# Key and query lengths summed in the decay bank and applied by GpSimd

## The edit

The raw keys and queries are transposed straight from PSUM. Their squares are summed by two matmuls into unused rows of the bank that holds alpha's and beta's projections, `dt_bias` is added there by a matmul with one row, and one transpose brings all to the scan's layout. 1/length is then computed on 128 and 64 columns a partition, the key's length goes into beta (once for the value, twice for the product with alpha), and GpSimd multiplies the query by its factor. |z| moves from VectorE to ScalarE. Slots and steps are set anew.

```diff
 PREP_SLOT = dict(
     xn=16,
-    ab_scan=24, z=25, minus_z=26, minus_abs_z=27, z_pos=29, v_scan=28, u_plus_2=33, u_rec=34, beta_den=35, minus_beta=36,
-    s=37, s2=38, h15=39, h13=41, h11=42, h9=43, k_unit=44, h7=45, h5=46, h3=47, k_scan=48, log1p=49, dt=50,
-    decay_log=51, gate_log=52, q_unit=56, q_scan=60)
+    xn=16, v_scan=22, k_scan=24, q_scan=28, ab_scan=32, z_pos=33, u_plus_2=36, u_rec=37, beta_den=38, minus_beta=39,
+    s=40, s2=41, h15=42, h13=43, h11=44, h9=45, h7=46, h5=47, h3=48, log1p=49, dt=50, decay_log=51, gate_log=52)
-PREP_ACT_STEP = dict(xT=0, x_sq=1, x_log=2, x_rinv=3, k_sq=5, q_sq=6, u=7, beta_exp=7, k_relu=8, k_log=9, k_rinv=10,
-                     gate_abs=10, gate_exp=11, q_relu=11, gate_ln=12, q_log=12, q_rinv=13, alpha=13, gate_sig=14, gate_rows=15)
+PREP_ACT_STEP = dict(xT=0, x_sq=1, x_log=2, x_rinv=3, k_sq=5, q_sq=6, z_abs=8, u=8, beta_exp=8, n_relu=9, n_log=9,
+                     k_rinv=9, q_rinv=9, gate_abs=10, gate_exp=11, gate_ln=12, alpha=13, gate_sig=14, gate_rows=15)
-PREP_POOL_STEP = dict(beta_v=11, minus_alpha_beta=14, k_scaled=14, gate=15)
+PREP_POOL_STEP = dict(beta_k=11, beta_kk=11, beta_v=12, q_scaled=13, minus_alpha_beta=14, k_scaled=14, gate=15)
-PREP_PE = ["xT", "xc", "var", "ab", "v", "k", "q", "g", "k_norm", "q_norm"]
+PREP_PE = ["xT", "xc", "var", "v", "k", "q", "ab", "g"]
...
+            pool.memset(dt_row[:, :], 0.0).then_inc(consts, 1)
+            pool.memset(ones_row[:, :], 1.0).then_inc(consts, 1)
+            pool.memset(pick_k[:, :], 0.0).then_inc(consts, 1)
+            pool.memset(pick_q[:, :], 0.0).then_inc(consts, 1)
...
+                elif name == "beta_k":
+                    pool.wait_ge(prep_dve, prep_at(PREP, c, "minus_beta"))
+                    pool.wait_ge(prep_act, prep_at(PREP_ACT, c, "q_rinv"))
+                    ins = g.tensor_tensor(bk[:, :, :], mbeta[:, :, :], krinv[:, :, :], ALU.mult)
+                elif name == "beta_kk":
+                    pool.wait_ge(prep_pool, prep_at(PREP_POOL, c, "beta_k"))
+                    ins = g.tensor_tensor(bkk[:, :, :], bk[:, :, :], krinv[:, :, :], ALU.mult)
+                elif name == "q_scaled":
+                    pool.wait_ge(prep_dve, prep_at(PREP, c, "q_scan"))
+                    ins = g.tensor_tensor(qS[p][:, :].rearrange("p (th i) -> p th i", i=D),
+                                          qR[:, :].rearrange("p (th i) -> p th i", i=D),
+                                          qrinv[:, :, :].rearrange("p t h -> p (t h)").unsqueeze(2)
+                                          .to_broadcast([P, TC * HL, D]), ALU.mult)
...
-                nc.tensor.matmul(ps_t[:, :], wab[:, :], xn[:, :], start=True, stop=True).then_inc(prep_pe, 1)
-                if c == 0:
...
-            def k_norm(i, p):
+            def decays_and_norms(i, p):
                 c = 2 * i + p
+                nc.tensor.matmul(ps_t[:, :], wab[:, :], xn[:, :], start=True, stop=False)
+                nc.tensor.matmul(ps_t[:, :], dt_row[:, :], ones_row[:, :], start=False, stop=False)
                 pe.wait_ge(prep_act, prep_at(PREP_ACT, c, "k_sq"))
-                pe.wait_ge(prep_dve, prep_at(PREP, c, "v_scan"))
-                nc.tensor.matmul(ps_n[:, :], head_ones[:, :], ksq[:, :], start=True, stop=True).then_inc(prep_pe, 1)
...
+                nc.tensor.matmul(ps_t[:, :], pick_k[:, :], ksq[:, :], start=False, stop=False)
+                pe.wait_ge(prep_act, prep_at(PREP_ACT, c, "q_sq"))
+                nc.tensor.matmul(ps_t[:, :], pick_q[:, :], qsq[:, :], start=False, stop=True).then_inc(prep_pe, 1)
...
+                elif name == "n_relu":
+                    need(prep_dve, PREP, "ab_scan")
+                    ins = nc.scalar.activation(sums[:, :, :], aview[:, :, 2 * HL:4 * HL], ACT.Relu, bias=minus_floor[:, :])
+                elif name == "n_log":
+                    need(prep_act, PREP_ACT, "n_relu")
+                    ins = nc.scalar.activation(slog[:, :, :], sums[:, :, :], ACT.Ln, scale=float(2 ** LOG_SHIFT), bias=floor[:, :])
...
-                elif name == "k_unit":
-                    act_did("k_rinv")
-                    ins = v.tensor_tensor(kE[:, :], ps_k[:, :], krinv[:, :], ALU.mult)
                 elif name == "k_scan":
-                    need("k_unit")
-                    ins = v.transpose(kS[p][:, :], kE[:, :])
-                elif name == "q_unit":
-                    act_did("q_rinv")
-                    ins = v.tensor_tensor(qE[:, :], ps_q[:, :], qrinv[:, :], ALU.mult)
+                    act_did("k_sq")
+                    ins = v.transpose(kS[p][:, :], ps_k[:, :])
                 elif name == "q_scan":
-                    need("q_unit")
...
-                    ins = v.transpose(qS[p][:, :], qE[:, :])
+                    act_did("q_sq")
+                    ins = v.transpose(qR[:, :], ps_q[:, :])
```

More of the change, by code:

```diff
@@ L33 @@
 PREP_SLOT = dict(
-    xn=16,
-    ab_scan=24, z=25, minus_z=26, minus_abs_z=27, z_pos=29, v_scan=28, u_plus_2=33, u_rec=34, beta_den=35, minus_beta=36,
-    s=37, s2=38, h15=39, h13=41, h11=42, h9=43, k_unit=44, h7=45, h5=46, h3=47, k_scan=48, log1p=49, dt=50,
-    decay_log=51, gate_log=52, q_unit=56, q_scan=60)
+    xn=16, v_scan=22, k_scan=24, q_scan=28, ab_scan=32, z_pos=33, u_plus_2=36, u_rec=37, beta_den=38, minus_beta=39,
+    s=40, s2=41, h15=42, h13=43, h11=44, h9=45, h7=46, h5=47, h3=48, log1p=49, dt=50, decay_log=51, gate_log=52)
 PREP = sorted(PREP_SLOT, key=PREP_SLOT.get)
@@ L119, in scan @@
         rmsw = sb("rmsw", [P, 1])
-        dt_bias = sb("dt_bias", [P, HL])
+        dt_row = sb("dt_row", [1, P])
+        ones_row = sb("ones_row", [1, W])
+        pick_k = sb("pick_k", [P, P])
+        pick_q = sb("pick_q", [P, P])
         a_log = sb("a_log", [P, HL])
@@ L130, in scan @@
         xT, xsq, xlog, xrinv, xn = (sb(n, [P, W]) for n in ("xT", "xsq", "xlog", "xrinv", "xn"))
-        ksq, qsq, klog, qlog, krinv, qrinv, kE, qE, aS = (
-            sb(n, [P, W]) for n in ("ksq", "qsq", "klog", "qlog", "krinv", "qrinv", "kE", "qE", "aS"))
+        ksq, qsq, aS, qR = (sb(n, [P, W]) for n in ("ksq", "qsq", "aS", "qR"))
+        sums, slog = (sb(n, [P, TC, 2 * HL]) for n in ("sums", "slog"))
+        krinv, qrinv, bk, bkk = (sb(n, [P, TC, HL]) for n in ("krinv", "qrinv", "bk", "bkk"))
         vS = sb("vS", [P, W])
@@ L136, in scan @@
         kabS = [sb(f"kabS{p}", [P, W]) for p in range(2)]
-        (z, nab, u, u2, s1, s2, zp, dlog, eb, eb1, mbeta) = (
-            sb(n, [P, TC, HL]) for n in ("z", "nab", "u", "u2", "s1", "s2", "zp", "dlog", "eb", "eb1", "mbeta"))
+        (zabs, u, u2, s1, s2, zp, dlog, eb, eb1, mbeta) = (
+            sb(n, [P, TC, HL]) for n in ("zabs", "u", "u2", "s1", "s2", "zp", "dlog", "eb", "eb1", "mbeta"))
         def held(at):
@@ L145, in scan @@
         poly, polyb, urec = (held(HL * D + SD + n * TC * HL) for n in range(3))
-        nz, dtt = urec, polyb
+        dtt = polyb
         alpha, mab = ([sb(f"{n}{p}", [P, TC, HL]) for p in range(2)] for n in ("alpha", "mab"))
@@ L163, in scan @@
         wv_negated = sem("wv_negated")
+        picked = sem("picked")
         x_in = [sem(f"x_in{p}") for p in range(2)]
@@ L230, in _ @@
             load(0, 0)
-            sp.wait_ge(consts, 1)
+            sp.wait_ge(consts, 14)
             wabv = wab[:, :].rearrange("p (g r) -> p g r", g=HG)
@@ L234, in _ @@
             sp.dma_start(wabv[:, :, HL:2 * HL], A["Wbeta"].rearrange("e (g r) -> e g r", g=HG)).then_inc(weights, 16)
+            sp.dma_start(dt_row[0:1, :].rearrange("o (g r) -> o g r", g=HG)[:, :, 0:HL],
+                         A["dt_bias"].rearrange("(o g h) -> o g h", o=1, g=HG)).then_inc(weights, 16)
             for dst, src in ((wk, "Wk"), (wq, "Wq"), (wv, "Wv"), (wg, "Wgate")):
@@ L281, in prep @@
                     ins = g.tensor_tensor(gE[p][:, :], gR[:, :], gsig[:, :], ALU.mult)
+                elif name == "beta_k":
[11 more added lines that the diff above has]
+                                          .to_broadcast([P, TC * HL, D]), ALU.mult)
                 elif name == "beta_v":
-                    pool.wait_ge(prep_dve, prep_at(PREP, c, "minus_beta"))
+                    pool.wait_ge(prep_pool, prep_at(PREP_POOL, c, "beta_k"))
                     ins = g.tensor_tensor(prod[p][:, :, :, D].rearrange("p t (h i) -> p (t h) i", i=D),
                                           vS[:, :].rearrange("p (th i) -> p th i", i=D),
-                                          mbeta[:, :, :].rearrange("p t h -> p (t h)").unsqueeze(2)
+                                          bk[:, :, :].rearrange("p t h -> p (t h)").unsqueeze(2)
                                           .to_broadcast([P, TC * HL, D]), ALU.mult)
@@ L290, in prep @@
                     pool.wait_ge(prep_act, prep_at(PREP_ACT, c, "alpha"))
-                    ins = g.tensor_tensor(mab[p][:, :, :], alpha[p][:, :, :], mbeta[:, :, :], ALU.mult)
+                    pool.wait_ge(prep_pool, prep_at(PREP_POOL, c, "beta_kk"))
```

(88 more changed lines are left out.)

## What the kernel has to compute

```python
q = (x @ Wq).reshape(b, s, H, D)
k = (x @ Wk).reshape(b, s, H, D)
v = (x @ Wv).reshape(b, s, H, D)
q = _l2norm(q) / math.sqrt(D)      # t / max(sqrt(sum(t*t)), 1e-12)
k = _l2norm(k)
dt = jax.nn.softplus(x @ Walpha + dt_bias)
alpha = jnp.exp(-jnp.exp(A_log) * dt)
beta = jax.nn.sigmoid(x @ Wbeta)

def step(state, inp):
    q_t, k_t, v_t, a_t, b_t = inp
    state = a_t[..., None, None] * state
    stored = jnp.einsum('bhij,bhj->bhi', state, k_t)
    delta = b_t[..., None] * (v_t - stored)
    state = state + jnp.einsum('bhi,bhj->bhij', delta, k_t)
    o_t = jnp.einsum('bhij,bhj->bhi', state, q_t)
    return (state, o_t)
```

## The kernel as it stood

| what | us |
|---|---|
| time, median of 3 runs (lowest to highest) | 2184.61 (2184.17 to 2186.61) |
| the profiled execution: its own time / its span | 2184.08 / 2182.4 |
| busy in the span: DVE / PE / ACT / POOL | 1772.2 / 1615.9 / 1476.9 / 1381.8 |
| busy from 40 to 640 us (inside the scan): DVE / PE / ACT / POOL | 557.47 / 457.48 / 456.47 / 338.51 |
| DVE waiting for ACT's decayed state, 40 to 600 us | 8.0 |
| DVE waiting for POOL's kabS, 40 to 600 us | 3.5 |

### Profiler output for the unedited kernel

The page is one execution under the profiler, slowest core; times in us unless marked ns, Lnnn a source line. Parts: engine busy times, 40 slices in busy tenths (PEclk is TensorE's granted clock), DMA queues, the critical chain, the costliest instruction groups (busy, mean ns, idle before and its releaser), DMA issues. The chain is left out here.

```text
span 2182.4 us, 52088 instructions
## 1 busy us (share of the span) xinstructions
PE 1615.9 (74%) x16844; PEld 1348.8 (62%) x16844; DVE 1772.2 (81%) x4769; ACT 1476.9 (68%) x3849; POOL 1381.8 (63%) x1497
## 2 busy tenths in 40 slices
PE   5778787787746489993899999999985559998000
PEld 1555555555536289982788888888885429997000
DVE  5999999999978978886899999999984888886222
ACT  4778787878732778881788888888884368886000
POOL 3556565656510077753899999999972017775776
PEclk8888888888855699997999999999995579999555
DMA  1001010100332033341122221222214103333232
GB/s 36 14 17 29 16 29 15 30 15 25 93 109 66 1 83 94 94 81 46 46 60 60 56 60 54 58 59 59 61 29 117 46 10 89 94 94 75 77 80 70
DMA packets 188966, 122.59 MB, mean 56 GB/s; under 512 B 24320, under 2 KB 177824, under 8 KB 188704
## 3 DMA queue, kind: packets, MB, share of 16 engines
q1 hardware_dynamic: 154016, 75.18, 12.3%
q0 software_dynamic: 17408, 35.69, 7.5%
q10 hardware_dynamic: 17280, 8.40, 1.3%
HBM read 66.22 MB, written 44.04 MB: 51 GB/s over the span
## 5 line engine op out<-in xcount | busy, mean ns | idle before, releaser
L1065 POOL DMA_INDIRECT ffn_xs<-normed,ffn_tokeni x288 | 320.8, 1114 | 347.9 <-DVE posi L1441 260.8
L1898 POOL TENSOR_TENSOR att_pl<-att_p,att_ph 128x384 f16<-128x384 f32 x512 | 454.4, 916 | 49.6 <-ACT att_ph L2119 41.6
L326 POOL TENSOR_TENSOR sq<-states,qS 128x256 f32<-128x256 f32 x256 | 243.0, 949 | 237.9 <-DVE states L754 236.3
L573 ACT ACTIVATE decayed<-states,alpha 128x64 f32<-128x64 f32 x1024 | 272.1, 336 | 106.5 <-DVE states L754 104.7
L2227 DVE TENSOR_REDUCE att_mx<-bank 128x3 f32<-128x384 f32 x512 | 279.4, 551 | 38.8 <-PE bank L1955 34.2
L2116 ACT ACTIVATE att_p<-bank 128x384 f32<-128x384 f32 x512 | 252.3, 493 | 60.2 <-PE bank L1992 55.8
L1272 ACT ACTIVATE ffn_h<-bank,b_cols 128x256 f32<-128x256 f32 x576 | 225.8, 474 | 61.7 <-PE bank L1160 60.2
L403 PEld LDWEIGHTS bank<-sq,ident 128*128 128x128 f32 x1024 | 224.9, 247 | 47.3 <-issue 25.6
L2119 ACT ACTIVATE att_ph<-bank 128x384 f16<-128x384 f32 x512 | 253.8, 496 | 0.0
L403 PE MATMUL bank<-sq,ident 128*128 128x128 f32 x1024 | 247.7, 413 | 3.0 <-POOL sq L326 3.0
L1460 DVE TENSOR_TENSOR ffn_hl<-ffn_h,ffn_hh 128x512 f16<-128x512 f32 x288 | 199.7, 693 | 39.2 <-ACT ffn_hh L1281 34.2
(11 more groups left out here) (340 smaller groups left out, 5009.4 us busy)
## 6 DMA issues: line engine op xcount, KB each, us to landing
slots<-ffn_ys SPq DMA_DIRECT2D x144, 128.0 KB, 2.2
ffn_x_all<-x SPq DMA_DIRECT2D x16, 512.0 KB, 4.6
normed<-ffn_xn ACTq DMA_DIRECT2D x32, 256.0 KB, 2.3
att_qz<-att_qp SPq DMA_DIRECT2D x256, 32.0 KB
ffn_xs<-normed,ffn_tokeni POOLq DMA_INDIRECT x288
xin<-in_x SPq DMA_DIRECT2D x64, 64.0 KB, 2.0
xres<-in_x SPq DMA_DIRECT2D x64, 64.0 KB, 2.0
x<-x SPq DMA_DIRECT2D x64, 64.0 KB, 1.8
```

The costliest lines, as they stand in the source:

```text
L326: nc.gpsimd.tensor_tensor(sq[:, t, :].rearrange("p (h i j) -> p h i j", h=HL, i=D), states[:, t, :].rearrange("p (h i j) -> p h i j", h=HL ...
L573: ins = nc.scalar.activation(decayed[:, 64 * h:64 * h + 64], states[:, (t - 1) % TC, 64 * h:64 * h + 64], ACT.Copy, scale=alpha[p][:, t, h ...
L1065: pool.indirect_dma_start(xs[j % AHEAD][:, r, :], None, A["normed"], bass.IndirectOffsetOnAxis(ap=tokeni[:, BR * j + r:BR * j + r + 1], ax ...
L1898: nc.gpsimd.tensor_tensor(pl[:, h % RP, :], p32[:, h % RP, :], ph[:, h % RP, :], ALU.subtract).then_inc(low_done, 1)
```

## Timing with the edit

The kernel now needs 0.56% more time.

The kernel became slower: 2195.57 us (median of 8 runs, 2193.69 to 2200.5) against 2184.3 us for the kernel before, a ratio of 1.0056 with a 95% interval of 1.0045 to 1.0067. The forecast was 2180.5 us. The profiled execution took 2197.11 us, its span is 2195.3 us.

A forecast was written before the change was run, and what follows sets the result against it. VectorE was taken to bound the scan, through a serial chain of four operations per time step. The terms -14.4 + 6.6 + 3 + 1 gave about -4 us, so 2180.5 us, with a range of 2172 to 2189 us.

The forecast's parts named there:

- Removing two products over 512 columns from VectorE: In the scan, per chunk: each product is worth about 0.48 us, two 0.96 us; 14.4 us over 15 prepared chunks.
- Three removed operations over 64 columns: In the scan's chunks on VectorE: they sit in the latency between links and are worth almost nothing.
- The last step of a chunk: The next chunk's first product still waits for GpSimd's kabS; about 0.44 us per chunk lost, 6.6 us in all.
- The prologue: Ahead of the scan: both squares are needed before the decays' transpose, about 1 us more, an estimate.
- shorter steps 10 and 12 make more such meetings: In the scan: VectorE products meeting busy GpSimd are slow (0.86 against 0.42 us); with ScalarE's crowding 0.2 us per chunk.
- ScalarE's crowded steps: Steps 8 and 9 of a chunk: ScalarE's short operations crowd there; with the GpSimd meetings 0.2 us per chunk, 3 us.
- The strongest way to the other side: Last six steps: GpSimd meetings and late decayed states cost twice each, some 0.8 us per chunk; about 2190 us.

## Afterwards

### Why the prediction was wrong

The forecast was about 4 us faster; the kernel became 11 us slower. The main cause: the new slots put two short VectorE operations and one of the chain's products into running GpSimd operations. The short ones, `u + 2` and `s * s`, belong to the softplus of the decay and work on 64 columns. A `tensor_scalar` from SBUF to SBUF (`u + 2`), and a `tensor_tensor` with two inputs in SBUF (`s * s`, the product), were held until GpSimd's operation was at its end: `u + 2` took 0.72 us instead of 0.23, `s * s` 0.80 instead of 0.22, the product of step 10 took 0.71 instead of 0.42. That is 1.36 us per chunk on the serial chain. With only slots and steps moved, so that GpSimd holds none of these three, nor `max(z, 0)`, which meets GpSimd's scaling of the output once that is moved out of the way of `s * s`, and with all of the change's work kept, the kernel took 2177.65 us, 0.9971 times the kernel before (0.996 to 0.9982).

Point by point:

- Removing two products over 512 columns from VectorE was priced at 0.48 us each, 0.96 us per chunk. This held: step 14, which lost one, went from 2.35 to 1.88 us.
- Three removed operations over 64 columns were said to be worth almost nothing. Nothing contradicts it, but it wasn't tried alone.
- The last step of a chunk was said to gain nothing, as the next chunk's first product waits for GpSimd's scaled key; 0.44 us per chunk was to be lost. This held: the wait grew from 0.23 to 0.71 us, in all from 3.5 to 10.6 us.
- The prologue was to cost 1 us more. The first state started at 35.1 us instead of 34.9. But in the variants of the changed kernel, whose prologues do the same work, it started anywhere from 34.3 to 35.8 us, so this term is neither confirmed nor refuted.
- The step that failed: "shorter steps 10 and 12 make more such meetings", which together with ScalarE's crowded steps was put at 0.2 us per chunk. The mechanism was named, for products that meet a busy GpSimd, but its size was 1.36 us, nearly seven times as much, and it was looked for in the wrong places. The steps that became shorter are 11, 12 and 14, and they brought next to no further meeting: the kernel before already had two products held per chunk (the first of a chunk, 0.86 us, and that of step 11, 0.64 us), and the changed kernel has the same two (the second in step 12 now, 0.62 us) and, in most chunks, 0.03 us on the product of step 15. The three that cost 1.36 us come from the new slots. The forecast took the short operations to be hidden between the links wherever they stand. Yet `u + 2` went from behind a reduction to behind the first product, where GpSimd's product of state and query has just begun (put one slot later alone, the kernel took 2188.86 us). `s * s` went to where GpSimd scales the output. And a reciprocal behind the state delays the next product until GpSimd has started first.
- ScalarE's crowded steps 8 and 9, in the same 0.2 us, cost nothing that the trace shows: VectorE's waits for the decayed state fell from 8.0 to 4.3 us.
- The strongest way to the other side was described as these meetings and late decayed states costing about 0.8 us per chunk, for 2190 us. The first half was what happened, and went beyond it; the second did not happen.

The rest of the sum came out close: without its 3 us for the meetings and ScalarE's crowded steps it is -6.8 us, and the kernel in which GpSimd holds none of the four was 6.1 us faster than the kernel before beside it (2183.74 us).

The ledger of one chunk, in us, from the traces: -0.96 (two products), +0.48 (wait for the scaled key), +0.49 + 0.29 + 0.58 (`u + 2`, product, `s * s`), +0.06 (rest, not traced to a cause): 0.94. That is the difference between 36.07 and 37.01, taken from chunks that wait equally long, 0.31 us, for the decayed state. Over the 15 prepared chunks this would be 14 us; 3.7 us come back, as many chunks of the kernel before waited longer for that state (their median is 36.36 us), and the scan's last state started 10.5 us later.

That it is a hold and not a wait for data is shown from three sides. With `u + 2` written to PSUM in the same slot it took 0.22 us in the middle of GpSimd's operation (2188.56 us); ScalarE's result, its input, had been finished for 0.6 us in both kernels. In the kernel before, moved by one slot into GpSimd's operation, it took 0.72 us, and the kernel 1.0034 times as long. And in the changed kernel's own first chunk, which has no output to scale yet, `s * s` took 0.21 us; from the second on it took 0.80:

```profile
58.09 0.21 DVE L672 TENSOR_TENSOR s<-s 128x64 f32<-128x64 f32 x1
```

The Trainium skill, page "SBUF — State Buffer", section "Who interferes with whom", states a rule that fits this: the port pair that VectorE shares with GpSimd is an exclusive lock, and issue order decides who waits. These traces agree on the order: the same product takes 0.42 us issued 0.04 us ahead of GpSimd's operation and 0.71 us issued 0.30 us behind it. By the profile, though, the hold ended 0.12 to 0.19 us ahead of the end shown for GpSimd's operation, where that section has it last for the whole instruction. The ports themselves no run here shows.

The sizes of the three meetings do not add freely. With the reciprocal alone moved off the state, the product fell to 0.42 us and the kernel took 2194.57 us, no gain: `s * s`, next in line, was held until the same end of GpSimd's operation. With GpSimd's scaling of the output alone moved two steps ahead, the kernel took 2198.12 us: it then held `max(z, 0)` for 0.98 us.

### What to carry to other kernels

When work on VectorE is given new slots, go through each operation's memories and not only its size: here a `tensor_scalar` from SBUF to SBUF, or a `tensor_tensor` with two SBUF inputs, issued beside a running GpSimd operation lasted until that one's end, however short it was. Look in the profile for short operations whose mean has grown, and compare the chunk with one in which the GpSimd operation is absent. Move the short operation past GpSimd's end, write a `tensor_scalar` to PSUM where there is room, or let VectorE issue first; and after moving a GpSimd operation, see what it meets in its new place.

### What the runs showed of the hardware

A `tensor_scalar` over 64 columns took 0.72 us from SBUF to SBUF and 0.22 us from SBUF to PSUM, at the same moment of the same GpSimd operation. The price of a meeting can be read off the timeline. In the traces of all ten kernels, from 40 to 600 us, every product, `s * s`, `u + 2` and `max(z, 0)` that was held ended its own usual time after a point 0.12 to 0.19 us ahead of the end of GpSimd's operation. One issued at about that point paid next to nothing: `u + 2`, 0.78 us into an operation of 0.97 us, took 0.23 us.

Not every operation from SBUF to SBUF is held: the reciprocal into `mbeta` is issued 0.29 us into GpSimd's `sq` in the kernel before, and ahead of `sq` in the changed kernel, and averages 546 ns in both. VectorE and then POOL in the kernel before:

```profile
307.73 0.55 DVE L654 RECIPROCAL mbeta<-eb 128x64 f32<-128x64 f32 x1
```
```profile
307.44 0.96 POOL L326 TENSOR_TENSOR sq<-states,qS 128x256 f32<-128x256 f32 x1 [1.25 <-DVE states L754]
```

The cost runs the other way as well. GpSimd's `sq` of step 10 took 0.73 us when issued ahead of VectorE's product, and 0.97 us when issued 0.04 us behind it. Its `ounit` took 1.46 us in the changed kernel, where it was issued while that late product was running, and 1.27 us in the kernel with the reciprocal moved, where the product was over and only the held `s * s` met it.
